# A second block buffer for the normalisation passes, and later weight loads

**Profile.** One profiled execution on the slowest core, in us unless ns is written; L12 is line 12 of the kernel. 1 busy time (PEld: TensorE's weight loads), 2 busy tenths in 40 slices (PEclk: granted clock), 3 DMA queues, 4 the chain that ended last, 5 costly groups with the idle time before them and its releaser, 6 DMA issues.

```text
span 6396.5 us, 37498 instructions; the slowest of 8 cores (6337.2 to 6396.5 us)
## 1 busy us (share of the span) xinstructions
PE 2625.0 (41%) x9726; PEld 983.2 (15%) x9858; DVE 2958.9 (46%) x3720; ACT 1457.6 (23%) x2194; POOL 12.5 (0%) x18
## 2 busy tenths in 40 slices
PE   0265635075222222422222186171542487751352
PEld 0022211021000000000000032030220244430121
DVE  0200111365999999699999511212331333321332
ACT  0100011034333333433333111001111244430110
POOL 0000000000000000000000000000000000000000
PEclk9577855586555555555555598595776577765676
DMA  5212120310000000000000322315105100016113
GB/s 138 94 65 105 60 72 26 117 49 22 10 7 10 7 10 5 9 10 7 10 7 10 77 83 94 137 38 128 49 30 125 46 14 14 14 66 185 52 41 130
DMA packets 187796, 347.74 MB, mean 54 GB/s; under 512 B 29013, under 2 KB 38229, under 8 KB 186822
## 3 DMA queue, kind: packets, MB, share of 16 engines
q1 hardware_dynamic: 172950, 311.12, 14.0%
q0 software_dynamic: 14640, 34.21, 3.4%
HBM read 274.32 MB, written 104.86 MB: 59 GB/s over the span
## 4 chain that ended last, share of the span: by engine, by line
DVE 33%; PE 31%; DMA 19%; issue 10%; ACT 5%; DVEq 1%; ACTq 0%; SPq 0%; POOLq 0%
PE pb L233 30%; DVE arena L1258 18%; DMA xblk<-scr_x 8%; DVE arena L1267 5%; DMA scr_x<-xblk 3%; ACT arena L326 1%; DMA arena<-scr_x 1%; DVEq L68 1%; DMA scr_x<-arena 1%; DVE arena L459 1%; DVE arena L1247 1%; DVE arena L703 1%; PE ptrb L916 1%; DVE arena L707 1%; DVE arena L628 1%
## 5 line engine op out<-in xcount | busy, mean ns | idle before, releaser
L1258 DVE TENSOR_TENSOR_SCAN arena<-arena,hcar 128x1024 bf16<-128x1024 f32 x512 | 1199.8, 2343 | 0.1
L233 PE MATMUL pb<-arena,idn_sb 128*128 128x512 bf16 x1002 | 509.9, 610 | 1479.6 <-DVE arena L1267 1479.6
L233 PE MATMUL pb<-arena 128*128 128x512 bf16 (+2 forms) x3525 | 776.2, 370 | 379.0 <-DVE arena L712 234.7
L233 PE MATMUL pb<-xnbf,arena 128*128 128x512 bf16 (+1 forms) x3029 | 602.2, 359 | 312.0 <-DMA arena<-scr_x 112.2
L233 PEld LDWEIGHTS pb<-arena 128*128 128x128 bf16 (+1 forms) x3584 | 362.0, 102 | 790.0 <-issue 439.7
L1236 ACT ACTIVATE arena<-xblk,Aneg 128x1024 f32<-128x1024 f32 x256 | 293.9, 1148 | 678.1 <-DVE arena L1258 678.1
L1236 ACT ACTIVATE arena<-arena,Aneg 128x1024 f32<-128x1024 f32 x256 | 293.7, 1148 | 662.1 <-DVE arena L1258 658.9
L233 PEld LDWEIGHTS pb<-xnbf,arena 128*128 128x128 bf16 x3072 | 304.1, 102 | 611.1 <-issue 397.0
L233 PE MATMUL pb<-arena,ones_b 128*1 128x512 bf16 x384 | 140.4, 546 | 619.0 <-ACT arena L326 619.0
L233 PEld LDWEIGHTS pb<-arena,idn_sb 128*128 128x128 bf16 x1024 | 69.8, 104 | 1919.7 <-issue 1919.7
L1267 DVE TENSOR_TENSOR arena<-arena 128x1024 bf16<-128x1024 bf16 x512 | 351.1, 686 | 6.6
(11 more groups left out here) (146 smaller groups left out, 2465.7 us busy)
## 6 DMA issues: line engine op xcount, KB each, us to landing
xblk<-scr_x SPq DMA_DIRECT2D x64, 2048.0 KB
scr_x<-xblk SPq DMA_DIRECT2D x24, 2048.0 KB
arena<-scr_x SPq DMA_DIRECT2D x8, 2048.0 KB
scr_x<-arena SPq DMA_DIRECT2D x8, 2048.0 KB
xblk<-x_in SPq DMA_DIRECT2D x4, 2048.0 KB
arena<-scr_M SPq DMA_DIRECT2D x4, 2048.0 KB
scr_x<-arena SPq DMA_DIRECT2D x16, 512.0 KB
scr_yg<-xblk SPq DMA_DIRECT2D x32, 256.0 KB
```

Source lines behind the costliest of these rows:

```text
L233: return e.matmul(out=out, lhsT=lhsT, rhs=rhs, start=start, stop=stop)
L1258: P.emit("vector", lambda e, ET=ET, n=n: e.tensor_tensor_scan(out=hbufB[n % 2][:, :], data0=AbarB[n % 2][:, :], data1=bbufB[n % 2][:, :], ...
```

**Timings so far.**

| what | value |
|---|---|
| time, median of 2 runs | 6382.82 us |
| profiled execution, time | 6398.06 us |
| profiled execution, span of the slowest core | 6396.5 us |
| busy share of the span: PE, DVE, ACT | 41%, 46%, 23% |
| in the chain that ended last: block loads `xblk<-scr_x` | 8% of the span |
| first RWKV stage: first load of `ln_stats` starts, first load of the RWKV loop starts, its first large run of matmuls starts | 4329.58, 4439.71, 4481.96 us |
| second RWKV stage: the same three | 5841.29, 5945.67, 5987.33 us |
| Swin stage: the store before it starts, its first matmuls after `xn_build` start | 4817.88, 5043.11 us |
| third stage: last load of `xn_build` starts, second load from `scr_M` starts, matmuls start | 4104.72, 4120.05, 4162.30 us |
| one `ln_stats` block: square on ScalarE, 16 matmuls, two copies | 3.63, 6.43, 1.05 us |

**Task.**

```python
# layer 0
x = x + 0.5 * L0_ffn(layernorm(x), ...)    # filter in the Fourier domain
x = x + L0_attn(layernorm(x), ...)         # selective scan (Mamba), own rmsnorm and residual
x = x + 0.5 * L0_ffn(layernorm(x), ...)
# layer 1
x = x + 0.5 * L1_ffn(layernorm(x), ...)    # RWKV channel mix, three 1024x1024 weights
x = x + L1_attn(layernorm(x), ...)         # windows of 8 tokens, shifted by 4
x = x + 0.5 * L1_ffn(layernorm(x), ...)
```

**Modification.**

`ln_stats` and `xn_build` get a second block buffer, the first 4096 float32 columns of the arena, and take the two in turn. The loads of blocks 0 and 1 are issued ahead of the loop; the load of block b+2 is issued at the end of block b and waits for the last reader of block b. Since that piece of the arena is otherwise the home of weights, the weight loads of the RWKV, Swin and Mamba stages now wait for the VectorE and ScalarE work recorded so far, as do the two loads from `scr_M` in `ffn_apply`. The loop of `rwkv_apply` keeps its single buffer.

```diff
@@ -310,22 +310,41 @@
                 .broadcast_to((8, 16, 16, 8))), inc="sv")
         P.barrier()
 
+        xbB = [xblk, arf(0, 4096).rearrange("p (c b) -> p c b", b=BLK)]
+
         def ln_stats(want_sl2=False):
+            con_sv = {}
+            con_ss = {}
+            qvs = {}
+
+            def lnst_dma(blk):
+                if blk < 2:
+                    P.wait("sync", "sv")
+                    P.wait("sync", "ss")
+                    P.wait("sync", "st")
+                else:
+                    P.wait("sync", "sv", con_sv[blk - 2])
+                    P.wait("sync", "ss", con_ss[blk - 2])
+                P.dma("sync", xbB[blk % 2][:, :, :],
+                      scr_x3[:, :, blk * BLK:(blk + 1) * BLK])
+                qvs[blk] = P.val("qS")
+
+            lnst_dma(0)
+            lnst_dma(1)
             for blk in range(NBLK):
                 sl = slice(blk * BLK, blk * BLK + BLK)
-                P.wait("sync", "sv")
-                P.wait("sync", "ss")
-                P.dma("sync", xblk[:, :, :], scr_x3[:, :, sl])
-                qv = P.val("qS")
-                P.wait("vector", "qS", qv)
+                xb = xbB[blk % 2]
+                P.wait("vector", "qS", qvs[blk])
                 P.wait("vector", "st")
-                P.emit("vector", lambda e: e.tensor_copy(
-                    out=xcb[:, :, :], in_=xblk[:, :, :]), inc="sv")
-                P.wait("scalar", "qS", qv)
+                P.emit("vector", lambda e, xb=xb: e.tensor_copy(
+                    out=xcb[:, :, :], in_=xb[:, :, :]), inc="sv")
+                con_sv[blk] = P.val("sv")
+                P.wait("scalar", "qS", qvs[blk])
                 P.wait("scalar", "st")
-                P.emit("scalar", lambda e: e.activation(
-                    out=xsqb[:, :, :], in_=xblk[:, :, :], func=AF.Square),
+                P.emit("scalar", lambda e, xb=xb: e.activation(
+                    out=xsqb[:, :, :], in_=xb[:, :, :], func=AF.Square),
                     inc="ss")
+                con_ss[blk] = P.val("ss")
                 P.wait("tensor", "sv")
                 P.wait("tensor", "ss")
                 P.bank_wait(0)
@@ -343,6 +362,8 @@
                     out=s2row[:, sl], in_=pb[1][0:1, 0:BLK]), inc="ss")
                 P.bank_set(0, "ss")
                 P.bank_set(1, "ss")
+                if blk + 2 < NBLK:
+                    lnst_dma(blk + 2)
             P.wait("sync", "ss")
             P.dma("sync", st16[:, 0, :], s1row[:, :])
             P.dma("sync", st16[:, 1, :], s2row[:, :])
@@ -406,12 +427,26 @@
 
         def xn_build(r_idx=0, mr_idx=1, use_nw=False, sl2=False, roll=False,
                      xprime_only=False):
+            con_sv = {}
+            qvs = {}
+
+            def xnb_dma(blk):
+                if blk < 2:
+                    P.wait("sync", "sv")
+                    P.wait("sync", "ss")
+                else:
+                    P.wait("sync", "sv", con_sv[blk - 2])
+                P.wait("sync", "qS")
+                P.dma("sync", xbB[blk % 2][:, :, :],
+                      scr_x3[:, :, blk * BLK:(blk + 1) * BLK])
+                qvs[blk] = P.val("qS")
+
+            xnb_dma(0)
+            xnb_dma(1)
             for blk in range(NBLK):
                 sl = slice(blk * BLK, blk * BLK + BLK)
-                P.wait("sync", "sv")
-                P.wait("sync", "qS")
-                P.dma("sync", xblk[:, :, :], scr_x3[:, :, sl])
-                qv = P.val("qS")
+                xb = xbB[blk % 2]
+                qv = qvs[blk]
                 P.wait("tensor", "qS", qv)
                 if not use_nw:
                     P.bank_wait(2)
@@ -453,12 +488,14 @@
                     P.wait("vector", "ss", ssv)
                     b1v = b1f[:, :].unsqueeze(1).broadcast_to((128, 8, BLK))
                     b2v = b2f[:, :].unsqueeze(1).broadcast_to((128, 8, BLK))
+                P.wait("vector", "qS", qv)
                 t1_sv = {}
                 for hh in range(2):
                     hsl = slice(4 * hh, 4 * hh + 4)
-                    P.emit("vector", lambda e, b1v=b1v, hsl=hsl: e.tensor_tensor(
-                        out=tmp8[:, hsl, :], in0=xblk[:, hsl, :],
-                        in1=b1v[:, hsl, :], op=ALU.mult), inc="sv")
+                    P.emit("vector", lambda e, b1v=b1v, hsl=hsl, xb=xb:
+                           e.tensor_tensor(
+                               out=tmp8[:, hsl, :], in0=xb[:, hsl, :],
+                               in1=b1v[:, hsl, :], op=ALU.mult), inc="sv")
                     t1_sv[hh] = P.val("sv")
                 if xprime_only:
                     t2_sv = {}
@@ -472,8 +509,8 @@
                     for hh in range(2):
                         hsl = slice(4 * hh, 4 * hh + 4)
                         P.wait("vector", "sv", t2_sv[hh])
-                        P.emit("vector", lambda e, hsl=hsl: e.tensor_tensor(
-                            out=xblk[:, hsl, :], in0=xblk[:, hsl, :],
+                        P.emit("vector", lambda e, hsl=hsl, xb=xb: e.tensor_tensor(
+                            out=xb[:, hsl, :], in0=xb[:, hsl, :],
                             in1=tmp8[:, hsl, :], op=ALU.add), inc="sv")
                 elif not roll:
                     for hh in range(2):
@@ -498,9 +535,12 @@
                         out=xnbf[:, :, blk * BLK - 4:blk * BLK + 508],
                         in0=tmp8[:, :, :], in1=b2v, op=ALU.subtract), inc="sv")
                 P.wait("tensor", "sv")
+                con_sv[blk] = P.val("sv")
                 if xprime_only:
                     P.wait("sync", "sv")
-                    P.dma("sync", scr_x3[:, :, sl], xblk[:, :, :])
+                    P.dma("sync", scr_x3[:, :, sl], xb[:, :, :])
+                if blk + 2 < NBLK:
+                    xnb_dma(blk + 2)
             P.wait("vector", "qS")
 
         def ffn_precompute():
...
@@ rwkv_apply
+            P.wait("gpsimd", "sv")
+            P.wait("gpsimd", "ss")
             P.dma("gpsimd", Wr_v, W1_WrT.rearrange("(c p) n -> p c n", p=128),
                   inc="qG")
```

**Forecast.** The normalisation passes were taken as bound by a serial chain of load, work, next load. Stage gains of 48 + 98 + 34 + 36 + 22 + 34 = 272 us gave 6111 us, range 6070 to 6180.

**Effect.** Change in run time: -4.5%.

The changed kernel takes 6105.96 us (median of 11 runs) beside 6391.6 us for the kernel before (10 runs in the same series). The ratio is 0.9547, 95% interval 0.9508 to 0.9585: 4.5% faster. The forecast was 6111 us and "faster". The profiled execution has a span of 6097.5 us on its slowest core, against 6396.5 before: 299 us less.

The account below looks back on a forecast made before the run.

Parts of the forecast that it names:

- Three of four loads leave the chain of each pass: Statistics and plain normalising passes: the 8 us load runs under 11 and 14 us of work, saving 24 us each.
- The pass that writes back saves twice as much: Write-back pass, 34.5 us a block: some 18 us of work against 16 us of load and store, saving about 48 us.
- The third stage pays 14 us: Third stage: 48 us gained less 14, as the first scr_M load moves behind the last block's work; 34 net.
- RWKV gains in its statistics pass and loses some 10 us: Two RWKV stages: statistics gain 46 and 40 us; delayed weights, 48 us against 42 of mixing, leave 36 and 34 net.
- Swin gains 22 us: Swin, store to matmuls: 225 us becomes 8 + 64 + 66 plus exposed weights 49.5 + 15.4, about 203; 22 gained.
- The strongest way to no gain: Later stages lose 50 us more each to slow, contending weight loads, and overlapped loads hide only half: about 6380 us.

**Why the prediction was right.**

The main cause of the gain is that the block loads, and the stores of the pass that writes back, were taken out of the serial chain by issuing each load a block ahead. With the second buffer and the later weights kept, but every load issued only after the work on the block before it, the kernel took 6402.21 us, ratio 0.9997 to the kernel before in its series; with the loads ahead it takes 6105.96 us, ratio 0.9547.

The steps of the prediction are taken in turn. The statistics pass is `ln_stats`, the normalising pass `xn_build`. A stage's stretch runs from its first statistics load, or from the store just before it, to the first work after these passes; all six together took 1398.1 us before and 1104.7 after, on the slowest core.

- **Three of four loads leave the chain of each pass, 24 us per pass.** Right. With loads ahead in the statistics pass alone the six stretches came to 1250.2 us, against 1408.9 with no loads ahead: 158.7 us less, 26.5 per pass. Loads ahead in the normalising pass too gave some 25 us more in each stage with one plain pass. The work left had been put at 11 and 14 us a block, and a block then took 10.3 and 14.5. The statistics pass gives a little more than its three loads, since one of the two copies that end a block also left the chain.
- **The pass that writes back saves twice as much, 48 us.** Right: 18.9 us a block instead of 34.5. Together with its stage's normalising pass the order of loads gave 71.5 us, where 24 + 48 = 72 were forecast. Load and store, 16 us together, still fit under 18.9 us of work; by these numbers a pass with less than 16 us of work would be bound by its DMAs, which no run tried.
- **The third stage pays 14 us for its two matrix loads from `scr_M`, which now wait for the last block.** Right in size: with no loads ahead that stage was 17.4 us longer than before (13 by the median over the eight cores). With them it gained 33.6 us net against 34 forecast.
- **RWKV gains in its statistics pass and loses some 10 us waiting for the delayed weights.** The net was right (39.7 and 32.7 us against 36 and 34), but the path of the loss was wrong. Nothing waits for the weights. The sum set 48 us for the three weights against 42 us of mixing work, of which 8.6 were a block load. The weights did take 49.6 us, but they were issued 9.3 us before that load and landed 6 us before VectorE had finished mixing. The loss came from DMAs that ran beside the weights: in the first RWKV stage the block load took 13.3 us instead of 8.6, and a DMA of 8 KB that ends the statistics pass 7.5 instead of 2.0. That these make 10.2 us, the size forecast for the wait, is luck. With the weights started early these two took 7.9 and 1.9 us, and the loads ahead of them paid instead.
- **Swin gains 22 us.** The term that was mis-sized: the stretch came out at 189.5 us, not 203, a gain of 35.8. The sum had used 49.5 us for the largest weight, a time measured while block loads and a store ran beside it. Alone it took 37.4, and the second weight 13.2 instead of 15.4. These two differences are 14.3 us, and the forecast of the stretch missed by 13.5. A DMA's time read in a crowded stretch is no price for a quiet one.
- **The strongest way to no gain: the weights far slower beside the mixing work, and overlapped loads hiding only half.** Neither happened in this kernel; of each pass only the first load stayed in the chain. The danger is real, though. With the second buffer placed so that the weights could start early, block loads grew to 12.5 to 20.2 us and the RWKV stretches lost 16.8 and 16.6 us.

The net forecast of 272 us for the six stretches measured 293.4; the rest of the program moved by 6 us. By medians over the eight cores the stages gained 50, 97, 37, 35, 35 and 35 us, where 48, 98, 34, 36, 22 and 34 were forecast: only Swin, the fifth, is off. That the time itself came within 5 us of the 6111 forecast is in part luck, since the kernel before measured 6391.6 us in the later series and 6382.82 when the sum was made, and the gain was 286 us by these medians and not 272.

The Trainium skill, page "DMA: Bandwidth & Descriptors", section "Rules for kernel authors", says to overlap DMA with compute by issuing the DMA early and waiting on its semaphore late; the trace agrees, with 8 us per block out of the chain. The page names the fixed setup cost as what overlaps; here the whole load did. The same page, "Queues, rings and completion order", says that each DMA engine takes turns between the queues that have work for it. That fits the block load of 13.3 us beside a weight load against about 8 in quiet stretches, and the largest Swin weight's 49.5 beside block loads against 37.4: both sides pay.

**What to carry to other kernels.**

Find the loads that stand in the chain between two blocks, count them, and compare one load (with its store) to the work that is left: if the work is longer, a second buffer is worth all loads but the first, pass by pass. The second buffer is only worth what the order of the loads makes of it, so check that the load is issued a block ahead and that the queue doesn't hold it behind something else. Room for the buffer has a price in what it displaces: price the displaced DMAs by a stretch as quiet or as crowded as the one they move to, and look whether starting them later might also free the loads that they used to slow down.

**What the runs showed of the hardware beyond that.**

Of two DMAs that run side by side the small one can pay most in proportion. Beside an RWKV weight of 2 MB, a DMA of 8 KB took 7.5 to 8.5 us on the slowest core of each kernel with late weights, against 1.9 to 2.0 where the weights had landed by then; a block load of 2 MB took 11.9 to 13.3 us against 7.8 to 8.6.

Delaying the weights cost nothing in the sum. Starting them early, with the second buffer in another part of the arena, left the six stretches 10.3 us longer instead of shorter: what the weights gained by running early the block loads lost.

The same instructions ran at quite different granted clocks. Part of the longer time of the kernel with early weights lies in matmuls that no edit touched, which its slowest core ran at a lower granted clock. Busy time of each engine and granted clock in the first stage, from the load of its matrix `CC` to the next stage's statistics pass, first in the kernel after, then in the one with early weights (stretch, then us, busy us and count for PE, PEld, DVE, ACT, POOL, then PEclk, DMA share, GB/s):

```profile
258.00:741.00 483.00, 282.47 (x1254) 125.86 (x1280) 44.99 (x57) 29.74 (x48) 0.00 (x0) 0.81 0.22 79
```

```profile
260.00:796.00 536.00, 342.69 (x1280) 139.53 (x1280) 45.00 (x58) 29.75 (x48) 0.00 (x0) 0.71 0.20 71
```

That is 53 us between two runs of the same matmuls (on core 2 and core 5), at a mean granted clock of 0.81 and 0.71 of full speed; the busy time of VectorE and ScalarE is the same. The edit alone can't be the reason: in the same run with early weights, cores 4 and 5 had 0.71 in this stretch and the other six 0.80 to 0.81, and in the run with no loads ahead it was cores 2 and 3 that had 0.74 and 0.73 in theirs, against 0.79 to 0.80. So in both runs two neighbouring cores had the lower clock. What made the clock fall there no run shows.
